# A gather ring of 16 columns in place of 32 for the last two tiles of a recommender, and one more place for weight slabs

**Profile.** One profiled execution on the slowest core, in us unless ns is written; L12 is line 12 of the kernel. 1 busy time (PEld: TensorE's weight loads), 2 busy tenths in 40 slices (PEclk: granted clock), 3 DMA queues, 4 the chain that ended last, 5 costly groups with the idle time before them and its releaser, 6 DMA issues.

```text
span 1065.9 us, 14467 instructions
## 1 busy us (share of the span) xinstructions
PE 574.0 (54%) x3845; PEld 324.1 (30%) x3845; DVE 128.8 (12%) x157; ACT 137.3 (13%) x420; POOL 770.6 (72%) x819
## 2 busy tenths in 40 slices
PE   0003001200999870302799970300699998998888
PEld 0001000000445530101355640100254654456556
DVE  0101001001020221010020220010101210111101
ACT  0000000000122220000121220000121232232312
POOL 6777777777777777777777777777777777777720
PEclk9999555655999995655899995655799999998979
DMA  9941311311344531311334622311228237959983
GB/s 360 393 124 28 106 29 27 106 29 27 126 140 126 200 107 28 106 28 28 125 99 144 221 77 61 104 30 28 91 80 274 77 116 258 327 189 338 363 308 130
DMA packets 67478, 148.12 MB, mean 139 GB/s; under 512 B 21575, under 2 KB 21718, under 8 KB 67398
## 3 DMA queue, kind: packets, MB, share of 16 engines
q1 hardware_dynamic: 36908, 103.18, 26.7%
q0 software_dynamic: 26080, 26.76, 10.9%
q10 hardware_dynamic: 4410, 17.27, 4.3%
HBM read 147.14 MB, written 0.00 MB: 138 GB/s over the span
## 4 chain that ended last, share of the span: by engine, by line
POOL 70%; issue 23%; PE 4%; DMA 2%; ACT 0%; DVE 0%; POOLq 0%; ACTq 0%
POOL rows L522 70%; PE acc L793 3%; DMA rows<-table,idx_all 2%; POOL slot L522 1%; PE turned L733 0%; DMA idx_all<-idx 0%; DVE bags L547 0%; POOLq L357 0%; PE turned L719 0%; PE acc L752 0%; ACT by_batch L604 0%; PE lin_ps L841 0%; ACT hidden L612 0%; PE turned L741 0%; ACT y L696 0%
## 5 line engine op out<-in xcount | busy, mean ns | idle before, releaser
L522 POOL DMA_INDIRECT rows<-table,idx_all x808 | 763.8, 945 | 248.4 <-issue 244.9
L793 PE MATMUL acc<-slot,feat 128*32 128x128 f32 (+4 forms) x1380 | 249.4, 407 | 53.9 <-ACT feat L596 47.8
L793 PE MATMUL acc<-w_sb,hidden 128*128 128x416 f32 (+3 forms) x1280 | 243.8, 441 | 8.7 <-ACT hidden L617 5.2
L721 PE MATMUL turned<-consts,bags 128*128 128x128 f32 x39 | 10.3, 400 | 408.7 <-DVE bags L547 398.6
L793 PEld LDWEIGHTS acc<-slot,feat 128*32 128x32 f32 (+2 forms) x1380 | 131.9, 156 | 148.6 <-issue 79.2
L793 PEld LDWEIGHTS acc<-w_sb,hidden 128*32 128x32 f32 (+2 forms) x1280 | 120.2, 147 | 104.4 <-issue 80.7
L547 DVE TENSOR_REDUCE bags<-rows 128x128 f32<-128x1024 f32 (+2 forms) x75 | 90.5, 1229 | 500.9 <-DMA rows<-table,idx_all 500.8
L721 PEld LDWEIGHTS turned<-consts,bags 128*128 128x128 f32 x39 | 6.3, 197 | 415.9 <-DVE bags L547 308.9
L555 DVE TENSOR_TENSOR feat<-turned,feat 128x384 f32<-128x384 f32 (+4 forms) x72 | 31.8, 446 | 382.1 <-PE turned L733 348.6
L596 ACT ACTIVATE feat<-turned 128x512 f32<-128x512 f32 (+4 forms) x23 | 9.2, 398 | 486.0 <-PE turned L721 249.3
L604 ACT ACTIVATE by_batch<-acc 128x416 f32<-128x416 f32 (+4 forms) x88 | 39.6, 450 | 189.7 <-PE acc L793 177.9
(11 more groups left out here) (26 smaller groups left out, 80.2 us busy)
## 6 DMA issues: line engine op xcount, KB each, us to landing
slot<-w SPq DMA_DIRECT2D x134, 512.0 KB
slot<-table SPq DMA_DIRECT2D x1280, 0.2 KB
slot<-w SPq DMA_DIRECT2D x63, 256.0 KB, 5.0
slot<-table ACTq DMA_DIRECT2D x896, 0.2 KB
w_sb<-w ACTq DMA_DIRECT2D x2, 6656.0 KB, 38.6
rows<-table,idx_all POOLq DMA_INDIRECT x808, 2.7
rows<-w SPq DMA_DIRECT2D x18, 512.0 KB, 8.0
w_sb<-w ACTq DMA_DIRECT2D x1, 3328.0 KB
```

Source lines behind the costliest of these rows:

```text
L522: nc.gpsimd.indirect_dma_start(place, None, table_d, bass.IndirectOffsetOnAxis(ap=idx_all[:, chunk.index + g:chunk.index + g + 1], axis=0) ...
L721: last = nc.tensor.transpose(out, bag, ident)
L793: last = nc.tensor.matmul(sum_of(tile, p, s)[j * m:(j + 1) * m, 0:blocks[s].width], source[:, k], weights[:, column:column + blocks[s].width],
```

**Old kernel.**

| | before |
|---|---|
| time of three runs, median (us) | 1066.97 (1065.95 to 1067.85) |
| the profiled execution: time, span (us) | 1067.7, 1065.9 |
| mean granted TensorE clock | 0.811 of full speed |
| GpSimd (POOL) busy | 770.6 us, 72% of the span, 819 instructions |
| TensorE (PE) busy | 574.0 us, 54% |
| ScalarE (ACT), VectorE (DVE) busy | 137.3 us, 128.8 us |
| chain that ended last, by engine | POOL 70%, issue 23%, PE 4%, DMA 2% |
| gathers (line 522) | 808, busy 763.8 us, mean 945 ns, 244.9 us idle before them put down to issue |
| a gather from issue to landing | 2.7 us in the median |
| HBM read | 147.14 MB |

**Task.**

```python
# x: (512, 26, 8) indices into a table of 125000 x 64 floats
pooled = emb_table[x].sum(axis=2)              # 8 rows are summed for each of 26 fields
feat = pooled.reshape(512, 26 * 64)            # 512 x 1664
for w1, b1, w2, b2 in layers:                  # widths 1024, 1024, 512
    h = relu(feat @ w1 + b1)
    feat = relu(h @ w2 + b2 + feat)
y = sigmoid(feat @ lin_w + lin_b)
```

**Patch.** Two constants differ. The ring of the last two tiles goes from 32 columns to 16, eight chunks to four. As the areas are divided by `LAST_RING`, three of the four (not two) become places for w1 slabs from the 64-row tile's second layer on, and one (not two) in the last tile. Of the first 32-row tile's chunks VectorE sums 2, 4, 4, 1 around the 64-row tile's features, not 0, 6, 4, 1.

```diff
-REDUCED = {(128, 128): [0, 2, 2, 1], (128, 64): [0, 4, 4, 1], (64, 64): [0, 3, 2, 0], (64, 32): [0, 6, 4, 1],
+REDUCED = {(128, 128): [0, 2, 2, 1], (128, 64): [0, 4, 4, 1], (64, 64): [0, 3, 2, 0], (64, 32): [2, 4, 4, 1],
            (32, 32): [3, 4, 2, 0]}
...
-RING, LAST_RING = 64, 32
+RING, LAST_RING = 64, 16
```

**Estimate beforehand.** The prediction took GpSimd's gathers to set the end up to about 1021 us, so a gap before the last tile is paid in full: 1067.0 + 6.5 - 0.5 = 1073.0 us, range 1069.3 to 1075.5.

**Effect.** The edit cost 0.55% of the run time.

The changed kernel takes 1073.82 us (median of 5 runs, 1072.65 to 1074.5) against 1067.75 us for the kernel before (median of 5, 1065.95 to 1068.68). The ratio is 1.0055, with a 95% interval of 1.0044 to 1.0067: slower by 0.44% to 0.67%, which is 4.7 to 7.2 us of 1067.75.

What follows compares the result with a forecast made beforehand.

Steps and rivals of the forecast that it cites:

- Gathers set the end, so a gap is paid in full: GpSimd's gathers, one every 1.25 us, set the end up to about 1021 us; any gap in them is paid in full.
- The size of the gap: 6.5 us, less 0.5 us for a quicker landing: Before the last tile's first gather: 6.5 us waiting for the previous chunk's landing and sum; 0.5 us off for quicker landing.
- The sum, 1073.0 us: Whole kernel: 1067.0 + 6.5 - 0.5 = 1073.0 us.
- The short landing of 2.7 us as the low case: Last tile's start: gap only 2.1 us, third slab place saves 2 us, 1067.0 us; chances 0.03 faster, 0.05 within 0.2%.
- No other gap over a few tenths from four chunks in place of eight: Gathers elsewhere: the sum four chunks before, last gather 16 us earlier, covers landings; later sums at most a few tenths late.
- The two sums moved ahead cost nothing, and are needed: VectorE before the first features at 907.88 us: two sums free columns for chunks five and six, landing just in time.
- The third early place for a weight slab gains nothing: Weight loads: the chain holds no wait for a slab, so an earlier slab has nothing to shorten.
- The tail stays: After the gathers: last tile, its sums and products move back by the gap; the tail of 43 us is unchanged.

**Why the prediction was right.**

The main cause of the slower time is one wait of GpSimd. With 16 columns and 4 a chunk, the thirteenth chunk of the first 32-row tile falls on columns 0 to 3. The last tile also starts at column 0, so its first gather cannot be issued until the chunk gathered immediately before it has landed and been summed. In the changed kernel GpSimd stood idle for 5.70 us there, where 0.30 us between two gathers is the rule. The time rose by 1073.82 - 1067.75 = 6.07 us, with an interval of 4.7 to 7.2 us, and the 5.40 us of gap lie inside it. Two runs show that this wait is the cause, from both sides. With the last tile going on at column 4 of the same 16-column ring, and all else of the change in place, the kernel took 1066.64 us against 1066.44 for the kernel before on the same chip (ratio 1.0006, 0.9993 to 1.002). With the kernel before made to have this wait, and nothing else of the change, it took 1071.16 us (ratio 1.0032, 1.0011 to 1.0053).

Step by step:

- **Gathers set the end, so a gap is paid in full.** Right. The last gather moved from 1020.52 to 1025.54 us and the span from 1065.9 to 1071.3. With the old order of sums in the 16-column ring there were two gaps, 7.24 and 4.90 us; their sum is 12.1 us, and the time rose by 11.5 us, to 1077.92.
- **The size of the gap: 6.5 us, less 0.5 us for a quicker landing.** Right in kind and 0.6 us too large. It was built from the thirteenth chunk's sum in the kernel before, which started at 962.65 us, 7.15 us after that chunk's last gather. In the changed kernel it started 5.95 us after, which is 1.2 us less and not 0.5. The handing over from sum to gather was 0.26 us, where 0.2 was estimated without a row. The reason given, a quicker landing while no gathers follow, is neither shown nor contradicted. In the three profiles with this wait the sum started 5.95, 5.13 and 5.45 us after the gather, in the three without it 7.15, 6.29 and 5.99 us. The order fits, but it is one execution of each kernel, and no run changed this alone.
- **The sum, 1073.0 us.** The rise it gives, 6.0 us, agrees with the 6.07 us measured better than its terms do, and that is luck: the gap was 0.6 us smaller, and nothing in the profiles accounts for the other 0.67 us of the rise, which are within its interval. The time itself is 0.8 us over the forecast, nearly all of it because the kernel before took 1067.75 us in the comparison and 1066.97 us in the runs the forecast began from.
- **The short landing of 2.7 us as the low case.** It did not come about in any of the profiles with this wait. They show idle times of 5.70, 4.88 and 5.20 us. One unprofiled execution leaves it open (see below).
- **No other gap over a few tenths from four chunks in place of eight.** Right for the profiled execution of the changed kernel, where the narrowest place, the eleventh chunk of the first 32-row tile, waited 0.03 us over the rule. As a claim on the ring it was too safe. With the last tile going on at column 4, the program up to that place being the same, the place had a gap of 1.60 us in the profiled execution: the 64-row tile's second features came 1.25 us later than in the changed kernel, the sum that frees the columns stands behind them, and the gather was due 0.31 us earlier. A ring of four has no slack there.
- **The two sums moved ahead cost nothing, and are needed.** Right. They were done at 906.97 us, before features that TensorE released at 907.72. The new order alone gave 1066.65 us (ratio 1.0001, 0.9991 to 1.001), and the 16-column ring without it had the further gap of 7.24 us.
- **The third early place for a weight slab gains nothing.** Right as far as is seen. With the place and the small ring but without the gap, the kernel took 1066.64 us, within 0.2% of the kernel before. The place was never tried by itself, so a gain of a few tenths, or one that the 1.60 us gap took back, isn't ruled out. The chain of the kernel before had no wait that the profile puts down to a slab. The one stop of TensorE in the tail that could hide such a wait is 0.37 us at 1044.73 us, ahead of a product with w1 and put down to issue; in the changed kernel it is 0.50 us, and with the last tile going on at column 4, where TensorE was earlier there, 1.57 us.
- **The tail stays.** Right for these two profiles: 44.6 us before and 44.4 us after, from the last sum but one to the end. It is not a fixed length, though: with the last tile going on at column 4 it was 41.5 us, at a higher clock of TensorE.

What stays open: one of the six executions with the wait alone took 1065.56 us, as fast as the kernel before. No profile was taken of it, and whether its landing was short or its tail quick isn't known.

**What to carry to other kernels.**

When a ring is made smaller, write down for each first use of a column which earlier chunk held it, above all where a tile starts again at column 0: a restart can put two neighbouring chunks on the same columns and turn a buffer of four into one of one. Where an engine's stream of issues is the whole chain, as with gathers 1.25 us apart here, such a meeting costs the full landing, the sum and the handing over, less the 1.25 us after which the gather was due: 5.93 + 0.44 + 0.26 - 1.25 = 5.4 us. A place for an earlier weight load had nothing to pay this back with here, as no wait on the chain was put down to a weight. Going on where the last tile stopped removed the wait and cost nothing that could be measured (1066.64 us, against 1066.44 for the kernel before); but with four chunks the ring has no slack left, and it gained nothing either.

**What the runs showed of the hardware.**

TensorE's granted clock in the tail differed between executions of nearly the same program. With it went a tail of 41.5 us in place of 44.6, and two pieces of the chain, shown below, hold 2.7 of these 3.1 us. In the kernel before, TensorE had waited 2.63 us for a sum ahead of 1021.76 us; its clock was 0.50 from 1022 to 1030 us and 0.52 from 1030 to 1035. In the run with the last tile going on at column 4 it had waited 3.13 us ahead of 1022.97 us; its clock was 0.51 from 1024 to 1026 us, but 1.00 from 1026 to 1040. TensorE's timeline, the kernel before first:

```profile
1021.76 0.63 PE L719 MATMUL turned<-consts,bags 128*128 128x32 f32 x2 [2.63 <-DVE bags L547]
```

```profile
1022.97 0.64 PE L719 MATMUL turned<-consts,bags 128*128 128x32 f32 x2 [3.13 <-DVE bags L547]
```

The chain's piece of 96 matmuls in the first product with w2 took 6.19 us in the one and 4.36 us in the other (start, length, what it was in; the kernel before first):

```profile
1028.72 1.93 PE acc L793 x16
...
1031.06 6.19 PE acc L793 x96
```

```profile
1028.78 1.07 PE acc L793 x16
...
1030.11 4.36 PE acc L793 x96
```

A wait of about 3 us stands ahead of both falls, and the half clock lasted far longer in one than in the other; what decided that, the traces don't show. In the run that had the wait of the gathers alone, the clock fell too, to 0.50 from 1032 to 1038 us, after shorter stops, of 0.83 us ahead of 1026.54 and 1.53 us ahead of 1030.36.

The same can reach the gathers by way of the features. At 896 us eight matmuls of 416 columns took 1.62 us in the changed kernel, whose clock was 1.00 from 896 to 900 us, and 3.04 us in the run with the last tile going on at column 4, whose clock was 0.57 there (the changed kernel first):

```profile
896.62 1.62 PE L793 MATMUL acc<-w_sb,hidden 128*64 128x416 f32 x8 [0.47 <-ACT hidden L612]
```

```profile
896.29 3.04 PE L793 MATMUL acc<-w_sb,hidden 128*64 128x416 f32 x8 [0.47 <-ACT hidden L612]
```

The features of that run were 1.25 us late from there on, and this makes up most of its gap of 1.60 us ahead of the eleventh chunk. In the 16-column ring with the old order of sums the same eight took 2.81 us at a clock of 0.61, and its features came 1.1 us later than in the kernel before. Part of its further gap of 7.24 us, where 5.5 was expected, comes from this. With a ring this short, a lower clock of TensorE can hold up the gathers.
